# A fused graph-attention and routed-expert kernel: every second tile's first weights by a transfer, gathers paced by TensorE's count, one graph's sums behind the tile loop

## The edit

Four things change.

1. The tiles with an odd number from 13 on (73 of 158) get their first weights by a transfer of SP from DRAM (`load_weights`, 128 x 256 values, 128 KB) straight into the ring `w1_cur`, instead of by a DVE copy. The transfer waits until the matmuls that used the ring place 12 tiles earlier are done. In SP's loop two of them stand behind each token load, for tiles 7 and 5 before the loaded batch. PE waits for the copies of the others and for the transfer. SP now reads the experts' numbers into registers too.
2. POOL's gathers wait for a count of PE's own: `s_pace` ("expert_product_begun") goes up at each tile's first matmul of either product, 316 times in all; gather k waits for 60 plus twelve fifths of k, at most 316.
3. `STATS` ends at graph 10: graph 11's sums move from tile 156 to behind the tiles.
4. `LAST_PARTS` is three tiles and then one.

The diff, cut to its core:

```diff
-    LAST_PARTS = ((0, 2), (2, 4))
-    FIRST_PAIRS = 16
+    LAST_PARTS = ((0, 3), (3, 4))
+    FIRST_PRODUCTS = 60
+    W1_BACK = 7
...
+        s_w1_dma = [sem(f"expert_w1_loaded_{u}") for u in range(WS // 2)]
+        s_pace = sem("expert_product_begun")
...
-        STATS = {g: 46 + 10 * g for g in range(G - 2)}
+        STATS = {g: 46 + 10 * g for g in range(G - 5)}
...
-            return min(FIRST_PAIRS + (g * TPG * K + n) * 3 // 5, NT // 2)
+            return min(FIRST_PRODUCTS + (g * TPG * K + n) * 12 // 5, 2 * NT)
...
+        def by_dma(t):
+            return t >= WS and t % 2 == 1
+        def copied(end):
+            return sum(not by_dma(t) for t in range(end))
+        def w1_loaded(eng, t):
+            eng.wait_ge(s_w1_dma[t // 2 % (WS // 2)], 16 * sum(by_dma(o) for o in range(t % WS, t + 1, WS)))
...
+            def load_weights(t):
+                sp.wait_ge(s_mm1, (t - WS) // 2 + 1)
+                sp.dma_start(w1_cur[:, t % WS, 0:F],
+                             w1[bass.ds(experts.of(pos(t)), 1), :, :].rearrange("a p f -> p (a f)")).then_inc(
+                    s_w1_dma[t // 2 % (WS // 2)], 16)
...
             for n in range(NT + SD):
                 if n < NT and n % BT == 0:
                     load_tokens(n // BT)
+                for t in (n - W1_BACK, n - W1_BACK + 2):
+                    if n % BT == 0 and t < NT and by_dma(t):
+                        load_weights(t)
...
-                        pool.wait_ge(s_hr, pairs_for_gather(g, i * K + j))
+                        pool.wait_ge(s_pace, products_for_gather(g, i * K + j))
...
-                    pe.wait_ge(s_w1, 2 * p + 2)
+                    pe.wait_ge(s_w1, copied(2 * p + 2))
+                    if by_dma(2 * p + 1):
+                        w1_loaded(pe, 2 * p + 1)
...
+                            if c == 0:
+                                m1.then_inc(s_pace, 1)
...
+                        if c == 0:
+                            m2.then_inc(s_pace, 1)
...
                 for t in batch(b):
-                    weights_copy(t)
+                    if not by_dma(t):
+                        weights_copy(t)
```

More of the change, by code:

```diff
@@ L343, in last_tile, with products_for_gather @@
             return min(8 * (g - GROUPS[u][0] + 1) + E - 1, REAL[u]) - 1 + REAL[0] * u
-        def pairs_for_gather(g, n):
-            return min(FIRST_PAIRS + (g * TPG * K + n) * 3 // 5, NT // 2)
+        def products_for_gather(g, n):
+            return min(FIRST_PRODUCTS + (g * TPG * K + n) * 12 // 5, 2 * NT)
         def pairs_for_scatter(g, i, j):
@@ L537, in store_results @@
                                  y[:, v:v + len(r), :]).then_inc(s_st[group_of(t) % SG], 16)
+            experts = TileNumbers(sp, expert_i, E - 1)
+            def load_weights(t):
[3 more added lines that the diff above has]
+                    s_w1_dma[t // 2 % (WS // 2)], 16)
             for n in range(NT + SD):
```

## The program it belongs to

```python
x = x + gnn(_layernorm(x), adj)                  # 16 graphs, attention over 512 x 512 edges
# the expert layer, on _layernorm(x):
gate_logits = x @ gate_w + gate_b                # 16 experts
topk_vals, topk_idx = jax.lax.top_k(gate_logits, 2)
topk_w = softmax(topk_vals)
h = relu(einsum('bsh,ehf->bsef', x, w1) + b1)    # w1: 16 experts x 128 x 256
expert_out = einsum('bsef,efh->bseh', h, w2) + b2
moe = sum over the two chosen experts of topk_w * expert_out
y = x + moe
x = x + layernorm(y) * gamma + beta
```

## The kernel as it stood

| | us |
|---|---|
| times of three runs | 551.95, 555.43, 561.11 |
| their median | 555.43 |
| the profiled execution | 558.59 |
| its span, first to last instruction | 557.0 |

### Its profile

One profiled execution on the slowest core, in us unless ns is written; L12 is line 12 of the kernel. 1 busy time (PEld: TensorE's weight loads), 2 busy tenths in 40 slices (PEclk: granted clock), 3 DMA queues, 4 the chain that ended last, 5 costly groups with the idle time before them and its releaser, 6 DMA issues.

```text
span 557.0 us, 11259 instructions
## 1 busy us (share of the span) xinstructions
PE 445.4 (80%) x3049; PEld 378.2 (68%) x3071; DVE 410.2 (74%) x1807; ACT 317.9 (57%) x860; POOL 308.9 (55%) x336
## 2 busy tenths in 40 slices
PE   7899999999888998887886887988869789796100
PEld 5577767776666776666786877978859789695000
DVE  5557988888888889778665676497758678676845
ACT  3888877787788887774564334544444545343000
POOL 3202477767667777556455535664554555644770
PEclk9999999999999999997899799798998799979555
DMA  7646748535644342821033345465545556534331
GB/s 233 227 128 223 214 179 221 202 129 205 203 163 160 81 179 101 243 86 40 24 101 82 109 113 140 102 156 156 147 127 145 142 152 166 139 87 128 98 82 47
DMA packets 86402, 78.83 MB, mean 142 GB/s; under 512 B 13971, under 2 KB 71747, under 8 KB 85062
## 3 DMA queue, kind: packets, MB, share of 16 engines
q1 hardware_dynamic: 77574, 60.99, 36.9%
q0 software_dynamic: 8192, 16.86, 10.7%
q10 hardware_dynamic: 576, 0.26, 0.2%
HBM read 44.44 MB, written 33.65 MB: 140 GB/s over the span
## 4 chain that ended last, share of the span: by engine, by line
PE 35%; DVE 33%; issue 14%; another core or an unknown queue 7%; ACT 6%; POOL 3%; DVEq 1%; ACTq 1%; DMA 0%; POOLq 0%
PE bank L1052 11%; PE bank L1034 11%; DVE bn L1114 3%; DVE prob L1130 3%; DVE no_edge L1108 3%; PE bank L1021 2%; DVE row_out L1172 2%; POOL yy L652 2%; PE bank L923 2%; PE bank L884 2%; DVE x_sb L1155 2%; DVE mv L1119 2%; DVE z L1143 2%; ACT hidT L801 2%
## 5 line engine op out<-in xcount | busy, mean ns | idle before, releaser
L596 POOL DMA_INDIRECT expert_bins<-row_out,slots x128 | 135.8, 1061 | 79.7 <-DVE slots L1341 36.9
L652 POOL DMA_INDIRECT yy<-expert_results,slots x128 | 123.4, 964 | 99.8 <-ACT hidT L801 48.5
L801 ACT ACTIVATE hidT<-bank,b_cols 128x128 f32<-128x128 f32 x316 | 87.3, 384 | 110.4 <-remote 62.2
L1034 PE MATMUL bank<-xgT,w_cur 128*128 128x128 f32 x632 | 88.8, 289 | 20.8 <-issue 18.0
L1052 PE MATMUL bank<-w_sb,hidT 128*128 x632 | 91.1, 300 | 9.9 <-issue 6.2
L1034 PEld LDWEIGHTS bank<-xgT,w_cur 128*128 128x128 f32 x632 | 81.6, 204 | 24.1 <-issue 22.0
L1404 DVE SCALAR_TENSOR_TENSOR y<-bank,xg 128x128 f32<-128x128 f32 x158 | 46.9, 342 | 65.9 <-remote 53.5
L1052 PEld LDWEIGHTS bank<-w_sb,hidT 128*128 128x128 f32 x632 | 83.7, 211 | 11.5 <-issue 11.2
L902 PEld LDWEIGHTS bank<-vh,probT 128*128 128x128 f32 x512 | 64.1, 194 | 16.5 <-issue 13.9
L902 PE MATMUL bank<-vh,probT 128*128 128x128 f32 x512 | 66.4, 278 | 2.1 <-ACT probT L684 2.1
L894 PE MATMUL bank<-featT,qT 128*128 128x512 f32 x128 | 65.3, 592 | 1.3
(11 more groups left out here) (155 smaller groups left out, 710.0 us busy)
## 6 DMA issues: line engine op xcount, KB each, us to landing
adj_sb<-in_adj_dram SPq DMA_DIRECT2D x16, 1024.0 KB
expert_bins<-xg SPq DMA_DIRECT2D x10, 1032.0 KB, 8.4
expert_results<-y SPq DMA_DIRECT2D x78, 128.0 KB
xg<-expert_bins SPq DMA_DIRECT2D x38, 258.0 KB
x_sb<-in_x_dram SPq DMA_DIRECT2D x16, 256.0 KB
out_dram<-x_sb SPq DMA_DIRECT2D x15, 256.0 KB
expert_bins<-row_out,slots POOLq DMA_INDIRECT x128
yy<-expert_results,slots POOLq DMA_INDIRECT x128
```

The lines of the kernel that those rows point to most:

```text
L596: nc.gpsimd.indirect_dma_start(bins[u], bass.IndirectOffsetOnAxis(ap=slots[:, g, i, j:j + 1], axis=0), row_out[:, r, j, i, :], None).then_ ...
L652: nc.gpsimd.indirect_dma_start(yy[:, b, i, j * D:(j + 1) * D], None, results[0:rows, :], bass.IndirectOffsetOnAxis(ap=slots[:, g, i, j:j + 1],
L801: r = nc.scalar.activation(hidT[:, t % NB, c * P:(c + 1) * P], hidden_of(t, c), ACT.Relu, bias=b1_cols[:, bass.ds(e * FC + c, 1)])
L1034: m1 = mm(hidden_of(t, c), w1_cur[:, t % WS, c * P:(c + 1) * P], xgT[:, t % NB, :], start=True, stop=True)
```

## Timing with the edit

New time over old: 0.967, so faster.

The changed kernel takes 533.8 us (median of four runs, 532.5 to 535.7) against 553.7 us (548.8 to 561.1) of the kernel before: a ratio of 0.967 with an interval of 0.959 to 0.976, for which the run of 561.1 us is left out, since some executions of a kernel fall into a state that is some per cent slower. The prediction was 540 us in a range of 520 to 564.

A forecast was written before the change was run, and what follows sets the result against it. Gathers in flight holding up PE's issue were taken to bound the expert stage; 558.6 - 13 (pace) - 1 (copies) - 1 (tail) = 543.6 us, 540.5 in the median's frame, rounded to 540, range 520 to 564.

The forecast's parts named there:

- The place and the cause: Expert stage, batches 9 to 38: gathers in flight hold up PE's issue, losing 1.61 us per batch, 46.6 us in all.
- the pace's term: Gathers before the tail, 31.5 batches: PE's own count cuts the loss to 1.19 us per batch, -13 us.
- the lower bound of 0.8: PE's stall per run of gathers: 0.8 us if POOL has just ended a gather, a gain of 31 us.
- The slower rival: Expert stage: short pauses leave PE 2.7 us of work per run, decisive under 4.0; about 578 us, chance 0.14.
- the reading ahead of it: Run of seven gathers before: three (483.54, 484.79, 486.04) start at or after PE's stop at 483.77 us.
- The first rival, loss by number: Expert stage: loss goes with the number of gathers, not grouping, 0.48 us each; 553 us, chance 0.23.
- Copies off DVE: Ring filling, 293 to 302 us: half of eight weight copies taking 2.66 us falls away, -1 us.
- the bound I had named: Behind the ring-filling copies: the saving is 0 if the following wait of 4.06 us swallows it.
- Transfers: SP's weight loads in the expert stage: 4 to 5 us each, within the 6.8 us lead, so 0.
- The estimate of 2.3 us: Time of one 128 KB weight transfer from about 2 us fixed cost plus bandwidth per engine; no lateness.
- The third rival: Weights late in each of 37 batches: half a microsecond +18 us, about 555; 1.6 us +59, near 597; chance 0.08.
- Tail: Last 23 gathers, now 21 after the last tile: POOL ends about 1 us sooner relative to PE, -1 us.

The follow-up runs named there:

- in eights: Kernel before, with gathers paced by PE's product count, but all eight gathers of a graph waiting for the same count: 595.5 us, ratio 1.078.

## Review

### Why the prediction was right, point by point

**The place and the cause: right.** PE's loss of "issue" goes with the gathers, wholly: 1.61 us per batch before, 0.02 with no gather beside the tiles. The pace alone brings all of the gain, and taking it back loses all of it.

**The size of the pace's term: -13 us forecast, about -19 measured over the 29 steps, by two errors that partly cancel.** I took a stall of 1.5 us per pause and 5.4 us of PE's work between pauses. Measured: 27.8 us of loss over 36 pauses, 0.77 us each, slower instructions included, just under the lower bound of 0.8; and 152.5 / 36 - 0.77 = 3.5 us of work. The stop is shorter than I took it because POOL often has already paused when PE runs dry: by the trace PE doesn't stop for as much as 0.1 us in 18 of the 37 runs of gathers that begin in these steps, and in 9 more it stops only when the last issue has ended. It is back 0.8 us after the last issue in the rows above, not 1.1 to 1.6. The work is less, I think, because PE, after a short pause, starts with less than after the long pauses from which I had read the 5.4 us. The rows fit that without proving it: PE stops 3.7 us into a run behind a pause of 1.09 us (396.50 to 400.19), and 5.2 and 5.5 us into runs behind pauses of 2.81 and 2.31 us. Loss per batch: 0.77 / 3.5 x 4.30 = 0.95 us, where I had 1.19. That the errors cancel is luck: the first alone would have made the forecast -31 us (0.77 / 5.4 x 4.30 = 0.61 us per batch), the second alone +7 us (1.5 / 3.5 x 4.30 = 1.84).

**The slower rival half came true.** It said that short pauses leave PE less work per run, and it would decide under 4.0 us. The work fell to 3.5 us. But that point was worked out at a stall of 1.5 us; at 0.77 us it lies at 0.77 x 4.30 / 1.61 = 2.1 us. The rival failed by holding one of two linked terms fixed. A smaller slip lies in the reading ahead of it: of the three gathers said to start at or after PE's stop the first, at 483.54, starts 0.23 us before it.

**The first rival, loss by number: wrong.** 0.48 us per gather before, 0.28 after, 0.85 in eights: the same gathers.

**Copies off DVE: -1 us forecast, nothing found.** Batch 9 begins at 330.9 against 330.3. The copies at the start did fall from eight in 2.66 us to four in 1.31. But the wait behind them, the bound I had named, grew from 4.06 to 4.74 us and took up half of that, and other work of DVE between them the rest: DVE's rows of `y` stand 1.35 us earlier than before ahead of these copies (287.52 against 288.87) and 1.36 us earlier behind the wait (304.90 against 306.26).

**Transfers: 0 forecast, about +0.9% measured, some 5 us alone.** I looked for lateness, and there is next to none (none in the changed kernel's trace, 0.8 and 1.3 us in two others). I had named the shared DMA engines as what speaks against this edit, but put no price on it: that a transfer could cost without anyone waiting for it was not among my cases. The estimate of 2.3 us beside it takes its fixed cost from a section of that page ("Anatomy of one DMA" of "DMA: Bandwidth & Descriptors" in the Trainium skill) on transfers that POOL issues, and these are SP's; no view here gives their time from issue to landing. The third rival's times were also added up wrongly: from 540.5 us its +18 and +59 make 559 and 600 us, not 555 and 597.

**The last part of PE's work: not in my sum, -4.0 us.** Before, PE stood 3.72 us for the relu of the last pair, in a run of gathers; after, nothing of the kind.

**Tail: -1 us forecast, -0.7 measured, for another reason.** I expected POOL to end about 1 us sooner relative to PE. It ends later: PE's end to the last gather's start is 543.07 - 516.81 = 26.3 us before and 523.65 - 494.51 = 29.1 us after. What was won is on DVE: no stall like the 3.80 us is left, and the span ends 10 us after the last gather starts, instead of 14. These rows are the changed kernel's POOL and DVE at the end:

```profile
523.65 0.95 POOL L679 DMA_INDIRECT yy<-expert_results,slots  x1 [0.30 <-issue]
...
523.72 0.56 DVE L1547 TENSOR_TENSOR acc<-yy 128x384 f32<-128x384 f32 x1 [2.57 <-DMA yy<-expert_results,slots]
531.63 0.35 DVE L1581 SCALAR_TENSOR_TENSOR x_sb<-acc,final_rstd,x_sb 128x128 f32<-128x128 f32 x1
```

### What to carry to other kernels

When a busy engine shows gaps that wait for nothing, lay the timelines of the other engines beside them before pricing anything: here the whole loss went with runs of one engine's indirect transfers. Pace such transfers by a fine count of the engine that they hold, so that they stop when it stops; grouping alone moved this kernel from 531 to 595 us. And when two terms of a model are linked (how long a stop lasts and how much work lies between stops), vary them together before drawing a bound from one.

### What the hardware showed that I had not expected

- A run of POOL's indirect transfers holds up the issue of PE (a batch of 4.32 us without any, 5.2 us with runs of about three, 7.12 us with runs of eight), and in the tail DVE's too (gaps of 4 to 6 us with 42 gathers behind PE's end; the one at 530.83 us is ahead of an instruction that needs only DVE's own). Half the bytes per gather don't lessen the loss (steps of 5.36 and 5.39 us), and PE shows no gap beside a 5.2 us memset of POOL. By which path it happens stays open.
- Gathers of 64 rows took 0.92 us to issue against 0.96 us for 128, and the queue counted the same 8192 packets.
- 73 transfers of 128 KB for which PE waits 1.3 us at most in all cost about 0.9% (0.3 to 1.6).
- What runs of transfers cost PE is only in part idle time. PE's 1160 or so instructions of the 29 steps also take longer, at a lower granted clock: 125 us with no gather and a clock of 1.00, 145 us at 0.91 in the kernel before, 163 us at 0.83 with runs of eight.
